# Two streams of batches on one core: another order of the streams on every engine, and other places for the fillers of TensorE

## The chip, the cores and the metric

The kernel runs on one core of one Trainium2 chip. The metric is the device time of one execution in microseconds. The core has a matrix engine (TensorE, PE in the profile, its weight loads PEld), a vector engine (VectorE, DVE), an engine for functions of one argument (ScalarE, ACT), a general engine (GpSimd, POOL) and SyncE (SP), which issues the transfers (DMA). Each engine runs its own list of instructions strictly in order and waits on semaphores that other engines raise. A wait in one list therefore holds everything behind it in that list.

## The reference

Eight batches of 512 tokens with 128 features go through six steps with a residual each: a feed-forward layer of low rank, softmax attention with 16 heads of 8, the same feed-forward layer again; then a mixture of experts (a shared one and eight routed ones, the best two by a router), an attention by a second-order Taylor map of exp with 16 heads, and the mixture of experts again.

```python
x = x + 0.5 * _L0_ffn_ref(_layernorm(x), ...)     # part A: norm, low, up0, down0
x = x + _L0_attn_ref(_layernorm(x), ...)          # part A: qkv0, max, shift, exp, pv0, turn, out0
x = x + 0.5 * _L0_ffn_ref(_layernorm(x), ...)     # part A
x = x + 0.5 * _L1_ffn_ref(_layernorm(x), ...)     # part B: split, router, gate, route, expert
x = x + _L1_attn_ref(_layernorm(x), ...)          # part B: qk1, v1, sq, den, recip, num, scale, out1
x = x + 0.5 * _L1_ffn_ref(_layernorm(x), ...)     # part B
```

## The kernel before

**The steps.** A batch goes through part A (the first three lines) and then through part B. Each part is a fixed list of steps, `ORDER_A` and `ORDER_B`. A step is a piece that each engine does its share of; an engine that has no share in a step skips it. In part A: `load` (DMA), `stat`, `centre` and `norm` make a layer norm (VectorE computes statistics, GpSimd the scale, VectorE centres, TensorE transposes, ScalarE copies); `low`, `up0`, `down0` are the low-rank layer (ScalarE computes gelu in `up0`; `down0` 1 and 3 end in a sum on VectorE, L960); `qkv0` makes queries and keys, which SyncE lays out by DMA; `pad0` copies them masked. The attention has four groups of ten units. `max` n computes scores (TensorE) and their maxima (VectorE, L1009), `shift` g turns the maxima of a group into an offset that goes by DMA into the queries, `exp` n computes the scores again and their exponential (ScalarE, L816), GpSimd cuts the future off, `pv0` g multiplies by the values, `turn` g transposes and divides. `out0`, a norm, and the low-rank layer end part A. Part B: `take` copies the batch from where part A left it, `stat`, `centre`, `split` make the norm in two halves of 16 bits, `router`, `gate`, `route`, `expert` 0 to 7 are the first mixture, `qk1`, `v1`, `pad1`, then eight pairs of heads with five `sq` units, a `den` and a `num` each (ScalarE squares, L860; GpSimd cuts and adds), `recip`, `scale`, `out1`, and the second mixture (`split` 2, `router` 1, `gate` 2 and 3, `route` 1, `expert` 8 to 15), `store`.

**The streams.** There are two streams, L and R, each with its own half of the buffers and four of the eight PSUM banks. L: A1 does part A of seven batches, one after the other, and then B1 does part B of one. R: A2 does part A of one batch, then B2 does part B of seven. So at the start both do part A, in six turns L does part A of one batch while R does part B of another, and at the end both do part B. A batch made by A1 goes to B2 by two buffers (`mid_next`, `mid_after`): `take` of R's turn i waits until `down0` 3 of A1's batch i is done, although it takes the batch before. `load` of A1's next batch waits for the same `down0` 3. Within part A three banks serve as a ring, in part B two: a step's product waits until the bank that it fills has been read by the engine that reads it.

**The order.** On each engine, `LOOP` has a string of 1864 letters; `weave` reads it from left to right and takes the next step of L or of R. That order is the program of the engine; nothing is decided at run time.

```python
rest = {side: iter(part) for side, part in parts.items()}
return [(side, next(rest[side])) for side in turns]
```

**The fillers.** `WARM` gives for some steps a number of products of the identity with itself, 128 x 128 in float32 (two instructions each), whose result is overwritten. `warm` (L1181) issues them on TensorE after the step has got its bank and before it waits for its operand. Only the steps norm, split, low, up0, down0, qkv0, max (unit 0 of a group), shift, exp (unit 0), out0, router and scale have a place for them. Before, 401 fillers stand at 63 places.

In steps of one of the steady turns (B2's third batch), TensorE's order before is, with R's steps in brackets:

```
[take stat0 centre0 split0] pad02 max7-9 [router0 gate0] pad03 shift0 max10 [gate1] max11-13 [route0 expert0] exp0
[expert1] max14 [expert2-4] exp1 [expert5-6] max15 [expert7] exp2 max16 ... exp5 max19 [stat1 centre1 split1] shift1
exp6 [qk1] max20 exp7 max21 [v10] exp8 max22 ... exp12 max26 pv00 exp13 max27 exp14 [pad10 sq0-1] max28 exp15 max29
[v11] shift2 [sq2] ... [sq6] max35 exp22 max36 pv01 [sq7] ... exp32 pv02 ... [num2] pv03 [sq20-21] turn3
[sq22 den3 recip0 sq23-24 num3 scale0 sq25] stat2 centre2 norm2 [sq26-27] out0 [scale1 den4 ... scale3] stat3 centre3
norm3 [sq31-32] low1 [den5 sq33] up02 [sq34 out10] up03 [num5] down02 [sq35-36] down03 [sq37 ... num7 scale4-5]
load stat0 centre0 norm0 [scale6-7] low0 [out11] up00-1 down00 [stat2 centre2 split2] down01 [router1 gate2] stat1
centre1 norm1 [gate3] qkv0 [route1 expert8-10] pad00 max0-1 [expert11] max2 [expert12] pad01 max3 [expert13-15] max4-6
```

The functions below read these tables.

Of the kernel before, what the change touches and what calls it, by code (L numbers as in the profile page):

```python
# [143 lines left out]
def turns_of(body):  # L144
# [38 lines left out]
            RLLLLRRLLLLLRLLRRRRRRRLLRLRLLLLLLLLRRRLLRLLLRLLLLLLLLLLLLLLRRLRLLRLRLLLRLLRRLLRLRRLLLLRRRLLLLLLLRRLR
            LLRRLRRLLLRRLRRLRLLRRLLLLRLRRLLLRRLLLRRLRRRRRRRRLLLRRLRRRRRRRRLLLRRLRRLRRLRLRRLRRRRRRRRRRLLLLRRLRLLL
            RRRLRRLLLRLRRRRLLLRLRRRRLLLLLRRRRRLLLLRRLLLRLLLRRLRLRRRLRRLRLLLLLLLLRRRLLRLLLRLLLLLLLLLLLLLLRRRLLLRL
            RLLRLLRRLLRLLRRLRLLLRRLLLLRLLRLLRLRLRRRLLRLRLRRLLRLLRLLRLRLLRLLRRLLLRLRRLRRRRRRRRLLLRRLRRRRRRRRLLLRR
            LRRLRRLRLRRLRRRRRRRRRRLLLLRRLRLLLRRRLRRLLLRLRRRRLLLRLRLLRRRLLLRRRRRLLLLRRLLLLRLLLRRRLRRRLRRLLRLLLLLL
# [1298 lines left out]
```

## Time and profile before

| what | value |
|---|---|
| median of 3 runs | 1450.77 us (1449.39 to 1452.67) |
| span of the profiled execution, first to last instruction | 1445.7 us |
| mean granted clock of TensorE over it, as a share of full speed | 0.980 |
| instructions of TensorE, products and weight loads each | 10866 |
| filler instructions among the products | 802 |

Times in the rows are microseconds from the start of the span unless a mean in nanoseconds is named. The profiled execution is one execution; the median is that of runs without a profile. A product's length in a row includes its way through the engine, so that products that follow each other overlap in the rows. A row of a stretch has its two ends, its length, then the busy time of PE, PEld, DVE, ACT and POOL with the number of instructions in brackets, the granted clock, the share of the DMA engines and GB/s; a row of one line alone has that line's engine only. A row of a timeline has start, length, engine, line, operation, operands and count, and in square brackets the idle time before it and what ended it.

### The profile page before, as it was taken

What the parts mean: (1) busy time and instruction counts of PE and PEld (TensorE: products, weight loads), DVE (VectorE), ACT (ScalarE), POOL (GpSimd) and SP (SyncE); (2) the same over time, 40 slices, a digit from 0 to 9 for tenths busy, and PEclk for the clock granted to TensorE, in tenths of its full rate; (3) what the DMA queues carried; (4) which work ended last, traced back from release to release, by engine and by line L of the source; (5) the groups of instructions that cost most, each with busy time, mean ns of one, the idle gap of its engine ahead of it and who ended that gap; (6) DMA issues with size and microseconds to landing.
All of it is one profiled execution on the core that took longest, in us unless ns stands there. A gap on an engine that the chain in (4) does not pass through costs nothing. (4 is left out here: it accounts for less than half of the span.)

```text
span 1445.7 us, 28280 instructions
## 1 busy us (share of the span) xinstructions
PE 1288.7 (89%) x10866; PEld 777.4 (54%) x10866; DVE 945.8 (65%) x2923; ACT 724.3 (50%) x1245; POOL 439.5 (30%) x763
## 2 busy tenths in 40 slices
...
GB/s 121 44 2 2 8 23 37 9 9 14 10 52 2 9 18 13 45 1 9 22 9 45 2 9 23 1 52 2 8 30 1 45 1 1 1 52 45 2 2 16
DMA packets 37207, 28.85 MB, mean 20 GB/s; under 512 B 7960, under 2 KB 36304, under 8 KB 37072
## 3 DMA queue, kind: packets, MB, share of 16 engines
...
## 5 line engine op out<-in xcount | busy, mean ns | idle before, releaser
L1009 DVE TENSOR_REDUCE left<-bank 128x4 f32<-128x512 f32 x280 | 184.6, 683 | 29.8 <-PE bank L1273 28.0
L860 ACT ACTIVATE right<-bank 128x512 f32<-128x512 f32 x280 | 158.5, 596 | 82.8 <-PE bank L1383 73.6
L816 ACT ACTIVATE left<-bank 128x512 f32<-128x512 f32 x280 | 160.3, 598 | 78.4 <-PE bank L1294 76.9
L730 POOL TENSOR_SCALAR_AFFINE_SELECT left<-left 128x512 f32<-128x512 f32 (+1 forms) x144 | 83.0, 591 | 330.1 <-ACT left L816 295.9
L1207 PE MATMUL bank<-right,pairs 128*128 128x512 f16 x588 | 158.0, 391 | 13.6 <-DVE right L1088 6.7
L750 POOL TENSOR_SCALAR right<-right 128x1024 f32<-128x1024 f32 x168 | 152.6, 908 | 14.7
L730 POOL TENSOR_SCALAR_AFFINE_SELECT right<-right 128x256 f32<-128x256 f32 (+1 forms) x240 | 99.4, 426 | 151.5 <-ACT right L860 141.9
L1271 PE MATMUL bank<-left 128*128 128x512 f16 (+1 forms) x448 | 118.2, 312 | 29.5 <-DVE left L1009 21.6
L1109 DVE SCALAR_TENSOR_TENSOR right<-bank,right 128x128 f32<-128x128 f32 x448 | 125.9, 343 | 11.8 <-PE bank L1359 6.8
L1409 PE MATMUL bank<-right 128*32 128x256 f32 (+3 forms) x1792 | 133.1, 435 | 0.0
L1359 PEld LDWEIGHTS bank<-ew,right 128*128 128x128 f32 x896 | 114.1, 191 | 27.7 <-DVE right L1098 13.0
L1359 PE MATMUL bank<-ew,right 128*128 128x128 f32 x896 | 120.5, 278 | 8.8 <-DVE right L1098 6.3
L835 ACT ACTIVATE right<-bank 128x512 f32<-128x512 f32 x112 | 66.1, 597 | 109.3 <-PE bank L1207 108.5
L1294 PE MATMUL bank<-left 128*128 128x512 f16 (+1 forms) x448 | 104.5, 306 | 17.8 <-DVE left L1009 13.8
L719 POOL TENSOR_TENSOR right<-right,epsilon 128x4 f32<-128x4 f32 x25 | 5.4, 216 | 364.1 <-DVE right L923 364.1
L1184 PE MATMUL bank<-ident 128*128 128x128 f32 x802 | 107.4, 287 | 2.5 <-DVE left L1009 1.3
L1184 PEld LDWEIGHTS bank<-ident 128*128 128x128 f32 x802 | 100.1, 199 | 17.3 <-issue 9.3
L1383 PE MATMUL bank<-right 96*128 96x512 f16 x448 | 97.4, 301 | 5.1 <-ACT right L860 3.2
L1273 PE MATMUL bank<-negmask,identb 128*128 128x128 bf16 x512 | 98.9, 226 | 0.0
L1207 PEld LDWEIGHTS bank<-right,pairs 128*128 128x128 f16 x588 | 52.3, 100 | 73.2 <-DVE right L1088 13.1
L1409 PEld LDWEIGHTS bank<-right 128*32 128x32 f32 x1792 | 53.8, 109 | 64.8 <-issue 61.3
L1271 PEld LDWEIGHTS bank<-left 128*128 128x128 f16 x448 | 45.0, 100 | 69.8 <-DVE left L1009 27.2
...
## 6 DMA issues: line engine op xcount, KB each, us to landing
...
```

The source lines that it names most:

```text
L730: return pool.affine_select(out=v, in_=v, compare_op=ALU.is_ge, fill=fill, base=0, pattern=[[0, heads], [1, P]], channel_multiplier=-1)
L750: pool.tensor_scalar(v, v, 1.0, 1.0, ALU.mult, ALU.add).then_inc(h.masked1, 1)
L816: act.activation(h.probs[:, g % 2, u * S:(u + 1) * S], ps[:, :], ACT.Exp).then_inc(h.act, 1)
L860: act.activation(h.wts[:, p % 2, u * S:(u + 1) * S], ps[:, :], ACT.Square, bias=1.0, scale=FEAT ** -0.5).then_inc(h.act, 1)
L1009: dve.tensor_reduce(h.bmax[:, u * NT:(u + 1) * NT], ps[:, :].rearrange("p (b k) -> p b k", k=P), AX.X, ALU.max).then_inc(h.dve, 1)
L1109: last = dve.scalar_tensor_tensor(out=dst[:, t, :], in0=ps[:, t * P:(t + 1) * P], scalar=h.comb[:, t, e:e + 1], in1=h.acc[:, t, :], op0=AL ...
L1184: mm(ps[:, 0:P], ident[:, :], ident[:, :], start=True, stop=True)
L1207: done = mm(out, left, right, start=first, stop=last)
L1271: mm(ps[:, c0:c0 + n_keys], h.q0a[:, g, qt * P:(qt + 1) * P], h.kpad0[:, g * GH + j, 0:n_keys], start=True, stop=False)
L1294: last = mm(ps[:, c0:c0 + WIDTH[kt]], h.kpad0[:, g * GH + j, kt * P:(kt + 1) * P], h.q0a[:, g, kt * P:S], start=True, stop=True)
L1359: last = mm(ps[:, t * P:(t + 1) * P], h.hexp[:, e % 2, t * P:(t + 1) * P], ew2[:, e, :], start=True, stop=True)
L1409: last = mm(h.num[HD1 * j + c:HD1 * j + c + 32, kt * P:S], h.v1[:, kt, hd * HD1 + c:hd * HD1 + c + 32], h.wts[:, p % 2, c0:c0 + WIDTH[kt]] ...
```

## The change

All five strings of `LOOP` are replaced, with the same number of letters of each kind, and so is `WARM`: 318 fillers at 48 places. No step, no instruction but the fillers, no wait and no buffer is changed. On TensorE the order passes from one stream to the other 620 times (807 before), on VectorE 442 (467), on ScalarE 413 (491), on GpSimd 184 (176), on SyncE 35 (31). The new strings repeat themselves from turn to turn nearly letter by letter.

```diff
 WARM = {
-    ("A1", 0, "up0 1"): 6, ("A2", 0, "down0 0"): 8, ("A1", 0, "low 1"): 6, ("A2", 0, "out0"): 4,
-    ("A1", 0, "down0 2"): 4, ("A1", 1, "norm 0"): 19, ("A1", 1, "low 0"): 4, ("A2", 0, "down0 3"): 4,
-    ("A1", 1, "max 0"): 28, ("B2", 0, "split 2"): 2, ("B2", 0, "router 1"): 6, ("A1", 2, "exp 0"): 2,
-    ("B2", 1, "split 2"): 2, ("B2", 1, "router 1"): 4, ("B2", 2, "split 0"): 4, ("A1", 3, "up0 1"): 2,
...
-    ("B1", 0, "split 0"): 3, ("B2", 6, "split 1"): 7, ("B1", 0, "scale 0"): 5,
+    ("A1", 0, "low 0"): 2, ("A1", 0, "down0 0"): 4, ("A2", 0, "down0 0"): 4, ("A1", 0, "max 0"): 34,
+    ("A1", 0, "shift 0"): 5, ("A2", 0, "max 0"): 2, ("A2", 0, "shift 0"): 5, ("A1", 0, "norm 2"): 18,
+    ("A1", 0, "out0"): 2, ("A2", 0, "up0 2"): 5, ("A1", 0, "down0 2"): 4, ("B2", 0, "split 0"): 22,
+    ("B2", 0, "router 0"): 5, ("A1", 1, "down0 0"): 4, ("B2", 0, "split 1"): 2, ("A1", 1, "shift 3"): 2,
+    ("A1", 1, "down0 2"): 2, ("B2", 1, "split 0"): 22, ("B2", 1, "router 0"): 5, ("A1", 2, "down0 0"): 4,
+    ("B2", 1, "split 1"): 2, ("A1", 2, "shift 3"): 2, ("A1", 2, "down0 2"): 2, ("B2", 2, "split 0"): 22,
+    ("B2", 2, "router 0"): 5, ("A1", 3, "down0 0"): 4, ("B2", 2, "split 1"): 2, ("A1", 3, "shift 3"): 2,
+    ("A1", 3, "down0 2"): 2, ("B2", 3, "split 0"): 22, ("B2", 3, "router 0"): 5, ("A1", 4, "down0 0"): 4,
+    ("B2", 3, "split 1"): 2, ("A1", 4, "shift 3"): 2, ("A1", 4, "down0 2"): 2, ("B2", 4, "split 0"): 22,
+    ("B2", 4, "router 0"): 5, ("A1", 5, "down0 0"): 4, ("B2", 4, "split 1"): 2, ("A1", 5, "shift 3"): 2,
+    ("A1", 5, "down0 2"): 4, ("B2", 5, "split 0"): 22, ("B2", 5, "router 0"): 5, ("A1", 6, "down0 0"): 4,
+    ("B2", 5, "split 1"): 2, ("A1", 6, "shift 3"): 2, ("A1", 6, "down0 2"): 4, ("B1", 0, "router 1"): 7,
 }

 LOOP = {
     "all": {
         "pe": """
-            LLLLRRRRLRLLRLRLRRLLLLRRRRLLLLLLLLLLLLLLLLLLRRRRRRRRRRRRLRLRRLRRRLLRRLRRLRLRRLLLRRRLLRRRLLLLRLLLRRLL
-            RLRLRLRLLLRLLRRRLLLRRRLLRRLRLRRLRLRLLRLLLLRRLLRRLLLRRLLLLRRLLRLRRLRRRLLLRLRRRLRLRRLLRRLLLLRLLLLRRLLL
-            RRRLRRRRRRRLLLRRRLRRRRLLLLRRRLRLLLRRRRLLLLLRLLRLLRRLLLLLLLLLLLLLLLRRRRLLRRLLLLRLLLRRLRRLRRRRLLRLLLLL
...
+            RRRRLLLLLRLLLLRRRLLLRLLLLLLLRRRLLRLLLLLLLLLLLRRRRRRRRRRRRRRRRRRLLLLRRRLLRRLLLRRRLLLRRRLLLRRLLLLRRRRL
+            LLRRRLLRRRLLRRRLRRRLLLLRRRLLLRRRLLLLRRRRLRRLLLRRLRRRLLRLRLLRRRRRRRRRRLLLRRRRRRLLLRRRRRRLLLRRRLLRLRLL
+            RRLLRLLLLLLLLRRRLLLLRLLLLLRRRRRRLLLLRLRLLLRRRRRRLLLLRLRRRRRRRRRLLLRRRLRRLLLLRRRRRRRRRRRRRRRRRRRLLRRL
+            LLLRRRRRRRLLLRRRLLRRLLRRRRLLRRRRLRRLLRRLLRRLLLRRLLLRRLLRRLLLRRRLLLRRLLLLLRLLLRLRLLLLLLLRLLLRRLLLLRRL
+            LLRLLLLLLRRRLLLLLLLLLLRRLLLRRLLLRLLLLLLLLLRRRLLLLLRRRLLLRRLRRRRLLLRLRLLRLLRRRRRRRLLLLRLRRRRRRRRRLLLR
+            RRLRRLLLLRRRRRRRRRRRRRRRRRRRLLRRLLLLRRRRRRRLLLRRLLRRRLLRRRRLLRRRRLRRLLRRLLRRLLLRRLLLRRLLRRLLLRRRLLLR
...
         """,
...
```

In steps, the same turn on TensorE after:

```
[take stat0 centre0 split0 router0 gate0] load stat0 centre0 norm0 [gate1] low0 [route0 expert0-7] up00-1 down00
[stat1 centre1 split1] down01 [qk1 v10] stat1 centre1 norm1 qkv0 [pad10 sq0-1 v11 sq2-3 pad11 v12 sq4 pad12 v13 sq5
pad13 sq6-7 den0 sq8-9 num0] pad00 max0 [sq10-11] max1-2 pad01 max3 [sq12 den1 sq13-14 num1 sq15-16] max4-6 [sq17 den2]
pad02 max7 [sq18-19 num2] max8-9 [sq20-22 den3] pad03 shift0 [recip0 sq23-24 num3] max10 [scale0 sq25] max11-12 [sq26]
max13 exp0 [sq27 scale1 den4] max14 exp1 max15 [sq28-29] ... [num6] max31 exp18 max32 exp19 max33 exp20 max34 exp21
[den7 recip1 num7] max35 exp22 max36 pv01 exp23 max37 exp24 max38 exp25 max39 [scale4-5] shift3 turn1 exp26 [scale6-7]
exp27-29 [out11] exp30-32 pv02 exp33-35 turn2 exp36 [stat2 centre2 split2] exp37-39 pv03 turn3 [router1 gate2-3] stat2
centre2 norm2 [route1 expert8] out0 [expert9-12] stat3 centre3 norm3 [expert13] low1 [expert14] up02-3 [expert15]
down02-3
```

and VectorE's order around the beginning of a turn, after: `... [expert15] down03 [store take stat0] load stat0 [centre0] centre0 [split0 router0 gate0-1 route0 expert0-1] norm0 low0 ...`. On SyncE, `store` of a batch of R stands ahead of `load` of A1's next batch.

## Rows read from the trace of the kernel before

**Rows 1.** The page: busy time and share of each engine; the filler products' group.
```profile
PE 1288.7 (89%) x10866; PEld 777.4 (54%) x10866; DVE 945.8 (65%) x2923; ACT 724.3 (50%) x1245; POOL 439.5 (30%) x763
...
L1184 PE MATMUL bank<-ident 128*128 128x128 f32 x802 | 107.4, 287 | 2.5 <-DVE left L1009 1.3
```

**Rows 2.** Busy us of each engine in three stretches (length first, count in brackets).
```profile
0.00:196.00 196.00, 157.75 (x1229) 102.69 (x1229) 138.74 (x378) 82.52 (x145) 38.28 (x84) 0.97 0.12 36
374.10:1078.30 704.20, 634.41 (x5361) 380.88 (x5361) 463.66 (x1442) 363.69 (x622) 217.13 (x369) 0.98 0.07 18
1262.50:1445.70 183.20, 172.17 (x1557) 101.21 (x1555) 103.61 (x330) 91.04 (x161) 72.54 (x121) 1.00 0.09 23
```

**Rows 3.** The filler products of L1184 alone in the same three stretches.
```profile
0.00:196.00 196.00, 38.14 (x282) 0.97 0.12 36
374.10:1078.30 704.20, 44.14 (x325) 0.98 0.07 18
1262.50:1445.70 183.20, 6.84 (x56) 1.00 0.09 23
```

**Rows 4.** Eight stretches of the turn from 550.5 us, all engines.
```profile
550.50:561.80 11.30, 9.27 (x68) 6.09 (x66) 10.66 (x30) 4.74 (x7) 0.73 (x2) 0.85 0.08 24
561.80:577.70 15.90, 14.64 (x108) 11.49 (x107) 13.82 (x58) 8.79 (x13) 0.00 (x0) 1.00 0.00 1
577.70:599.50 21.80, 17.82 (x129) 8.89 (x127) 17.45 (x46) 12.29 (x22) 4.08 (x7) 0.92 0.12 31
599.50:644.30 44.80, 44.25 (x454) 21.70 (x452) 20.33 (x59) 32.69 (x63) 27.63 (x47) 1.00 0.09 22
644.30:653.50 9.20, 7.18 (x59) 4.55 (x55) 6.51 (x19) 3.89 (x7) 3.70 (x6) 1.00 0.00 0
...
676.10:702.90 26.80, 25.12 (x199) 17.71 (x192) 18.58 (x56) 9.77 (x16) 4.69 (x9) 1.00 0.00 1
702.90:719.70 16.80, 14.89 (x107) 11.47 (x104) 15.58 (x66) 6.55 (x10) 0.00 (x0) 1.00 0.16 44
719.70:723.90 4.20, 2.18 (x21) 1.80 (x21) 4.04 (x14) 0.00 (x0) 0.00 (x0) 1.00 0.26 78
```

**Rows 5.** The fillers alone in three of these stretches.
```profile
550.50:561.80 11.30, 1.72 (x12) 0.85 0.08 24
...
644.30:653.50 9.20, 2.05 (x16) 1.00 0.00 0
...
676.10:702.90 26.80, 6.82 (x52) 1.00 0.00 1
```

**Rows 6.** Timeline, VectorE and SyncE's queue, 495 to 501 us: start, length, row.
```profile
495.99 0.69 DVE L960 SCALAR_TENSOR_TENSOR mid_after<-bank,left 128x512 f32<-128x512 f32 x1 [4.70 <-PE bank L1243]
...
496.71 0.38 SPq L643 DMA_DIRECT2D left<-x_dram  x1
...
499.56 0.87 DVE L920 BATCH_NORM_STATS2 left<-left 128x6 f32<-128x128 f32 x4 [2.88 <-DMA left<-x_dram]
...
500.47 0.38 DVE L923 BATCH_NORM_AGGREGATE left<-left 128x2 f32<-128x6 f32 x4
```

**Rows 7.** Timeline of TensorE from expert 7 to sq 0, 929 to 951 us.
```profile
929.12 1.11 PE L1359 MATMUL bank<-ew,right 128*128 128x128 f32 x8
...
935.49 1.11 PE L1192 MATMUL bank<-ident,right 128*128 128x128 f32 x4
...
938.12 1.47 PE L1207 MATMUL bank<-right,pairs 128*128 128x512 f16 x6
...
950.90 0.38 PE L1383 MATMUL bank<-right 96*128 96x512 f16 x1
```

**Rows 8.** Timeline of TensorE: turn 3 of A1 and A2, last product of A1.
```profile
132.20 0.66 PE L1313 MATMUL bank<-ident,left 128*128 128x128 f32 x4
...
143.56 0.65 PE L1313 MATMUL bank<-ident,right 128*128 128x128 f32 x4 [0.82 <-DVE right L1026]
...
155.80 1.16 PE L1243 MATMUL bank<-v,left 128*128 128x128 f32 x8 [0.72 <-ACT left L785]
```

More of the change, by code:

```diff
@@ L183 @@
[L183 to L187, printed above, removed]
@@ new lines @@
+            RLLLLLLLRLLLRRLLLLLLRLLLRRLLLRLLRLLLLLLLLLRRRRLLLLLLLLLRRLLLRRLLLRLLLLLLLLLRRRLLLLLRRRLLLRRLRRRRLLLR
+            LRLLRLLRRRRRRRLLLLRLRRRRRRRRRLLLRRRLRRLLLLRRRRRRRRRRRRRRRRRRRLLRRLLLLRRRRRRRLLLRRLLRRRLLRRRRLLRRRRLR
+            RLLRLLRRRLLLRRLLLRRLLRRLLLRRRLLLRRLLLLLLLRLLLRLLRLLLLRLLLRRLLLLRRLRLLLLLLLLRRRLLLLLLLLLLRRLLLRRLLLRL
+            LLLLLLLLRRRLLLLLRRRLLLRRLRRRRLLLRLRLLRLLRRRRRRRLLLLRLRRRRRRRRRLLLRRRLRRLLLLRRRRRRRRRRRRRRRRRRRLLRRLL
+            LLRRRRRRRLLLRRLLRRRLLRRRRLLRRRRLRRLLRLLRRRLLLRRLLLRRLLRRLLLRRRLLLRRLLLLLRLLLRLRLLLLLLLRLLLRRLLLLRLLL
@@ new lines @@
+            LLLLLRLRRRRLLLLLLLLLLRRLLLRRLLLRLLLLLLLLLRRRLLLLLRRRLLLRRLRRRRLLLRLRLLRLLRRRRRRRLLLLRLRRRRRRRRRLLLRR
+            RLRRLLLLRRRRRRRRRRRRRRRRRRRLLRRLLLLRRRRRRRLLLRRLLRRRLLRRRRLLLRRRRRRLLRLLRRRLLLRRLLLRRLLRRLLLRRRLLLRR
+            LLLLLLLRLLLRRLLLLLLRLLLRRLLLLLLRRLLLRLLLRLLRRLLLLLLLLLRRLLLRRLLLRLLLLLLLLLRRRLLLLLRRRLLLRRLRRRRLLLRL
+            RLRLLLRRRRRRRLLLLRLRRRRRRRRRLLLRRRLRRLLLLRRRRRRRRRRRRRRRRRRRLLRRLLLLRRRRRRRLLLRRLLRRRLLRRRRLLRRRRLRR
+            LLRRLLRRLLLRRLLLRRLLRRLLLRRRLLLRRLLLLLRLLLRLLRLLLLLLRLLLRRLLLRRLLRLLLLLLLLRRRLLLLLLLLLLRRLLLRRLLLRLL
@@ new lines @@
+            LLLRRRRRRRRRRRRRRRRRRRRRRRRRLLRRRRLLLRRRRLLLLLLRRRRLLRRRLLLLLLLLLLLRRRRRRLLLLLLLLLLLLLLLLLLLLLLLLLLL
+            RRRRRRRRRRLLLLLLLLLLLRRRLLRRRRLLLLLLLLRLLLLRLLLLLLLRRLRRRLLRLRLRRRLLRLLLRLRRRLLRLRRRRRRRLLRLLLRRRRRR
+            RRLLRLLLRRRRRRRRRRRRRRLLLLLLLLLLLLLLRRRRRRRRRRRRRRRRRRRRRRRRRLLRRRRLLLRRRRLLLLLLRRRRLLRRRLLLLLLLLLLL
+            LLRRRRRRLLLLLLLLLLLLLLLLLLLLLLLLLLLRRRRRRRRRRLLLLLLLLLRRRLLRRRRLLLLLLLLRLLLLRLLLLLLLRRLRRRLLRLRLRRRL
+            LRLLLRLRRRLLRLRRRRRRRLLRRLLLRRRRRRRLLRLRRLLRRRRRRRRRRRRLLLLLLLLLLLLLLRRRRRRRRRRRRRRRRRRRRRRRRRLLRRRR
@@ new lines @@
+            LLLRRRRLLLLLLRRRRLLRRRLLLLLLLLLLLLLRRRRRRLLLLLLLLLLLLLLLLLLLLLLLLLRRRRRRRRRRLLLLLLLLLLLRRRLLRRRRLLLL
+            LLLLRLLLLRLLLLLLLRRLRRRLLRLRLRRRLLRLLLRLRRRLLRLRRRRRRRLLRLLLRRRRRRRRLLRLRRLLRRRRRRRRRRRRLLLLLLLLLLLL
+            LLRRRRRRRRRRRRRRRRRRRRRRRRRLLRRRRLLLRRRRLLLLLLRRRRLLRRRLLLLLLLLLLLRRRRRRLLLLLLLLLLLLLLLLLLLLLLLLLLLR
+            RRRRRRRRRLLLLLLLLLLLRRRLLRRRRLLLLLLLLRLLLLRLLLLLLLRRLRRRLLRLRLRRRLLRLLLRLRRRLLRLRRRRRRRLLRLLLRRRRRRR
+            RLLRLRRLLRRRRRRRRRRRRLLLLLLLLLLLLLLRRRRRRRRRRRRRRRRRRRRRRRRRLLRRRRLLLRRRRLLLLLLRRRRLLRRRLLLLLLLLLLLL
@@ new lines @@
+            LRRRRRRLLLLLLLLLLLLLLLLLLLLLLLLLRRRRRRRRRRLLLLLLLLLLLRRRLLRRRRLLLLLLLLRLLLLRLLLLLLLRRLRRRLLRLRLRRRLL
+            RRLLLLRRRLLRLRRRRRRRLLRLLLRRRRRRRRLLRLLLRRRRRRRRRRRRRRLLLLLLLLLLLLLLRRRRRRRRRRRRRRRRRRRRRRRRRLLRRRRL
+            LLRRRRLLLLLLRRRRLLRRRLLLLLLLLLLLRRRRRRLLLLLLLLLLLLLLLLLLLLLLLLLLLRRRRRRRRRRLLLLLLLLLLLRRRLLRRRRLLLLL
+            LLLRLLLLRLLLLLLLRRLRRRLLRLRRLRRRLLRRRRLLLRRLLLRRLRLRRLLRRLRLLRRRRRLRLRLRLLLLLRRLLRRRRRRLRRRRRRLLLLLL
+            LLLLLLLLRRRRRRRRRRRRRRRRRRRRRRRRRRRRRLLLLLLLLLLLLLLLLLLLLLLLLLRRRRLLLLRRRRLLLLRRRLLLLLLLRRRRRRLLLLLL
@@ new lines @@
+            RRLLRRRRLLRRRRLLLLLLLRRRRRLLRRLLLLRRRRLLRRLLRRLLRRLLRRRRRRLLRRRRRRRLLRRRRRRRLLLLLRRRRRLLRRRRLLRRRLLL
+            LLLLLLLLLLLLLLRRRRRLLLLLRRRRRRLLLLRLRLLRLLRRRRRRLLLLRLRRRRRRRRRLLLLRRRRRLLLLRRRRRRRRRRRRRRRRRRRRRRRR
+            RRRRRRRRRRRRLLLLLLLLLLLLLLLRRRRRRRRLLLLLRLLRRRRLLLLRRLLRLLRRRLLLLLRRRLLLLLLLLLLRRRLLLLLRLLRLLLLRRLLL
+            LRRLLLLLLRRRLLLLLLLLLLLLLLLLLLLLLLLLLLLLRRRRRRRRRRRLLLLLRRRRRRLLLLRLRRLLLLRRRRRRRLLLLRLRRRRRRRRRLLLL
+            RRRRRLLLLRRRRRRRRRRRRRRRRRRRRRRRRRRRRRRRRRRRRLLLLLLLLLLLLLLLRRRRRRRRLLLLLRLLRRRRLLLLRRLLRLLRRRLLLLLL
```

142 lines of the change are left out of this document (57 added, 85 removed), and 11 rows, old and new, of the table WARM.

## The prediction

> **What bounds the kernel now.** I read the engine table first: TensorE is busy 89% of the span, and one group of it, the filler products, is no work at all: 107.4 us of 1288.7 [rows 1]. So the program's own products take 1288.7 - 107.4 = 1181.3 us and the other 1445.7 - 1181.3 = 264.4 us are open: TensorE waits, or fills a wait. The edit changes no product but the fillers, so I forecast open time alone. Next I cut the span at the places where stream R begins a batch (its split 0). The reader takes, for a stretch, its length less TensorE's busy time [rows 2] plus the fillers in it [rows 3]. The start (to 196 us) has 196 - 157.75 + 38.14 = 76.4 us open, the last stretch 17.9, and the four steady turns from 374.1 to 1078.3 together 704.2 - 634.41 + 44.14 = 113.9, or 28.5 in a turn of 176.0. A turn's own products are (634.41 - 44.14) / 4 = 147.6 us: one batch through part A and one through part B. VectorE is busy 116 us of such a turn, ScalarE 91, GpSimd 54 [rows 2]; none of them sets a turn's length, though each sets waits.
>
> Then the same cut inside one turn, from 550.5 us on [rows 4, 5]. The interleaved middle, from sq 0 to scale 0, is 44.8 us long and has 0.55 us open. The open time lies where a chain through VectorE, GpSimd or a DMA has too little of the other stream beside it: 3.75 us from split 0 to expert 0, 3.98 from expert 7 to sq 0, 2.02 + 2.05 = 4.1 around scale 0, 1.68 + 6.82 = 8.5 from num 7 to expert 8, 1.3 in the first experts and 1.9 in the second, 2.1 from there to the next split 0. That is 26.1. The order of the streams decides how long these chains stand bare, so this table is what I redo.
>
> **The change part by part.** No instruction but fillers is added or removed. Fillers go from 401 to 318 products, two rows each. They stand ahead of a wait, so as long as they are shorter than it they cost nothing and their loss gives nothing; if all 83 stood outside waits, they would be worth 166 x 0.134 = 22 us by [rows 1]. I take nothing, since they are counted as open time. A change of function costs ScalarE a table load; counting such changes along its order gives 56 before and 55 after: nothing. What moves is the phase. Before, A's maxima run beside B's first experts, and A's tail and next head beside num 3 to the second experts. After, both streams begin a batch at one place, A's head lies beside B's first experts, its maxima and exponentials beside sq/den/num, its tail beside the second experts. A steady turn after, in open time, place by place:
>
> (i) *The common beginning.* A's last product is followed at once by take, split 0 and router 0 on TensorE, so nothing covers them. VectorE's order is take, R's stat 0, A's load and stat 0, then R's centre 0: A's statistics wait for the DMA, and R's centre 0 is queued behind them. The row of before: down0 3's sum starts at 495.99, the load is issued at 496.71, its statistics start at 499.56 and end at 500.85 [rows 6]; R's centre 0 then takes four instructions of about 0.28 (1.1 us). That puts split 0 about 6.1 us after 495.99, with the product's end and a hop 6.2. GpSimd's part for R runs inside the load's time. On SyncE the load now stands behind the store of the batch; the store waits for expert 15, which is done before down0 3, and costs its issue of 0.4 us inside other waits. Split 0 to router 0 is a copy, a subtraction and hops: 1.5 to 1.7 us as from split 1 to its consumer (936.6 to 938.12, [rows 7]); 1.6. From gate 0 to expert 0 I keep 1.3 of the 3.75 measured. Sum 9.1; bounds 6.5 (R's chain not held by the load) and 12 (the chain waits for A's norm 0 as well).
> (ii) *Experts 0 to 7*, 1.3 before [rows 4], now without maxima in VectorE's queue: 1.0.
> (iii) *Expert 7 to sq 0.* Expert 7's products end at 930.2 and split 1 starts at 935.49 [rows 7]: 5.3 us; between them now stand four up0 and eight down0 0 products, about 2.3 us by 1.47 for six and 1.11 for eight: 3.0 open. Split 1 to qk1 1.5, less down0 1 at 1.1: 0.4. From qk1's first product (938.12) to sq 0 (950.90) 12.8 us [rows 7]; qk1 itself has two groups of six in it and a wait between, some 3.8, so 9.0 are left, covered by v1 0 (1.47), norm 1 (0.7) and qkv0 (about 3: eight products at 1.1 and four of 512 columns in two passes, 2.0 by the six at 1.47): 3.9 open. Together 7.3. Before, VectorE ran maxima ahead of the pads in this chain; I take 1.3 off: 6.0, bounds 4 (as before) and 9.
> (iv) *sq 0 to scale 0.* The first pairs run with little of A beside them, on two banks: 1.5 in place of 0.55. Scale 0 follows den 3 by about 5 us of chain and has 3.1 us of num 3, sq and a maximum in it: 1.7. Sum 3.2; bounds 2 and 5.
> (v) *scale 0 to num 7*, interleaved throughout, some 47 us of products: 0.6 by the share of 599.5 to 644.3 [rows 4], doubled because four and five pairs of maximum and exponential stand alone in it: 1.2. On GpSimd A's first mask (exponential 3) now stands behind R's sq 28, as on TensorE: nothing as long as sq 28 is in time, and pv 0 waits if it is not.
> (vi) *num 7 to expert 8.* Scale 4 to out1, 8.5 us before in part, is now covered by A's last exponentials. Bare are exponential 39 to pv 3 (1.5), pv 3 to turn 3 (0.8), and turn 3 to norm 2: about 4.4 us of head (the 5.3 of [rows 7] less the experts' last sum of some 0.9) with 3.4 us of router 1 and gates in it, 1.0; gates 0.5. Sum 3.8; bounds 2.5 and 6.
> (vii) *expert 8 to A's last product.* 1.9 as before in the experts, gelu to down0 2 1.4, down0 2 to down0 3 0.7: 4.0; bounds 2.5 and 5.5.
>
> Sum 9.1 + 1.0 + 6.0 + 3.2 + 1.2 + 3.8 + 4.0 = 28.3 us a turn. That is what a turn has now (28.5): the search's phase gives back at the beginning what it wins at scale 0 and before expert 8. Six turns: 169.8.
>
> *The start.* After, it ends with both first batches, and the head of A's second is in turn 0. Before, A1 needs 132.20 to 156.96 from turn 3 to its last product, 24.8 us [rows 8], and A2 stands at turn 3 at 143.56 [rows 8] but ends later, because A1's next head is put in. Both tails side by side end near 143.6 + 24.8 - 1 = 167 us. The work in it is 119.6 us to 196 [rows 2, 3] less some 12.5 of the head (norm, low, up, down, qkv0 and seven maxima, an estimate by like products), 107: 60 open, where 76.4 were. *The end*, two B's: 17.9 as measured and 2 for their heads, 20. All: 60 + 169.8 + 20 = 249.8 open, 1181.3 + 249.8 = 1431 us of span. The median of the runs stands 5.1 us above the profiled span (1450.77 against 1445.7), so 1436 us: 1.0% faster, all of it from the start.
>
> **The clock.** From 550.5 to 561.8 the granted clock is 0.85 [rows 4], which is 3.4 us at 1.2 instead of 2.4 GHz, after a place that a turn later (719.7 to 723.9) is half open. The Trainium skill ("TensorE: Matmul & The Clock Gate", section "HAM oscillation — how this bites in real kernels") has it that stalls between bursts send the clock back to half, so that the next burst starts cold; that agrees with this row, and it speaks against a change that makes one bare place longer and has fewer fillers. By it the sum would be that of the third rival below.
>
> **The rivals.** *Slower: the common beginning costs its upper bound.* If (i) and (iii), the bare heads from A's last product to sq 0, cost 12 and 9 instead of 9.1 and 6.0, a turn has 34.2 us open: 6 x 5.9 = 35 more, 1471. For it speaks that both heads are latency alone and that VectorE serves them in one queue; against it that R's take and statistics fit in the load's time. From 2.4 us more a turn than I take (30.7 open) the kernel is slower than before. *Much faster:* with maxima gone from the experts' VectorE queue and all chains at their lower bounds but one or two, 22 us a turn: 6 x 6.3 = 38 less, 1398. For it speaks that the interleaved middle loses almost nothing [rows 4]. *The clock:* one more half-clock stretch of 6.8 us in each turn (3.4 us lost, the size of the one in [rows 4] doubled in length) is 6 x 3.4 = 20: 1456. Fillers in (i), 27 of them, about 6 to 7 us, speak against it; nothing fills the wait before sq 0. *No effect:* the start's 16 us go to the two B's at the end, which begin together: 1451.
>
> **How the numbers follow.** Forecast (1420 to 1447) 0.36; much faster 0.20; clock 0.14; slower 0.20; no effect 0.10. A difference under 0.2% can hardly be told from none. Faster by more than that 0.55 (forecast and much faster, less a little of its upper edge), within it 0.10, slower 0.35. Cases of both signs hold much, so the range takes in the bounds' rivals, 1392 to 1474; the likeliest's own is 1420 to 1447.
>
> **What would show it.** Right: turns of 175 us with about 28 open; a bare stretch of some 8 us after each of A's last products, in which split 0 waits for VectorE's centre 0; less open time around scale 0 and before expert 8; the first split 0 near 173 us. Wrong: turns over 177.5 us, or half-clock stretches before sq 0 in every turn; or maxima that still wait for VectorE in the middle; or a start that ends after 180 us.

## The result, and the profile after

The changed kernel takes 1465.26 us (median of 4 runs, 1463.83 to 1466.51) where the kernel before, beside it on the same chip, takes 1450.08 (4 runs, 1449.17 to 1452.67): ratio 1.0107, 95% interval 1.0090 to 1.0123. It is 1.1% slower; the forecast was 1436 us and faster. The profiled execution took 1465.65 us with a span of 1463.9.

The page of the changed kernel, TensorE's busy time and the filler products (answers to [rows 1]):

```profile
PE 1279.8 (87%) x10700; PEld 750.8 (51%) x10700; DVE 957.4 (65%) x2923; ACT 733.5 (50%) x1244; POOL 440.8 (30%) x763
...
L1180 PE MATMUL bank<-ident 128*128 128x128 f32 x636 | 84.0, 285 | 4.5 <-DVE left L1005 1.6 <-ACT left L787 1.5 <-DVE right L1005 1.2
```

The program's own products take 1279.8 - 84.0 = 1195.8 us, and 1463.9 - 1195.8 = 268.1 us are open. Before it was 1181.3 and 264.4. So over the span the same products take 14.5 us longer and the open time, TensorE's waits and fillers together, hardly moves. The sum hides two movements, though, as the next rows show: by the forecast's cut the start has 19.5 us less open (76.4 to 56.9), and the six turns behind it have 20.4 more (264.4 - 76.4 - 17.9 = 170.1 to 190.5).

The start (to the fillers ahead of the first split 0), the four steady turns and the end, first all engines, then the fillers alone; length, busy us of PE, PEld, DVE, ACT and POOL, granted clock, DMA share, GB/s (answers to [rows 2, 3]):

```profile
0.00:167.40 167.40, 134.96 (x1051) 84.43 (x1052) 120.77 (x318) 76.66 (x134) 34.67 (x75) 0.96 0.12 37
347.60:1071.30 723.70, 635.86 (x5327) 368.48 (x5326) 469.76 (x1448) 367.03 (x620) 218.88 (x372) 0.97 0.06 17
1252.10:1463.90 211.80, 192.88 (x1670) 114.73 (x1670) 127.18 (x420) 106.28 (x180) 75.50 (x127) 0.98 0.07 19
```
```profile
0.00:167.40 167.40, 24.48 (x171) 0.96 0.12 37
347.60:1071.30 723.70, 38.34 (x301) 0.97 0.06 17
1252.10:1463.90 211.80, 1.73 (x14) 0.98 0.07 19
```

A steady turn takes 180.9 us (before 176.0). It has (723.70 - 635.86 + 38.34) / 4 = 31.55 us open and products of (635.86 - 38.34) / 4 = 149.4 us, where [rows 2, 3] gave 28.5 and 147.6. The start has 56.9 open, the end 20.65.

One turn of the changed kernel, cut at the places of the forecast (split 0, expert 0, expert 7, sq 0, den 0, scale 0, num 7, expert 8), and the fillers in the stretches that have any (answers to [rows 4, 5]):

```profile
528.70:541.80 13.10, 11.31 (x90) 8.54 (x88) 9.03 (x32) 3.87 (x6) 3.11 (x6) 1.00 0.08 21
541.80:555.70 13.90, 13.62 (x97) 10.79 (x97) 12.70 (x55) 6.67 (x11) 0.00 (x0) 1.00 0.00 1
555.70:576.00 20.30, 14.52 (x80) 7.80 (x78) 11.94 (x43) 10.75 (x17) 3.10 (x6) 1.00 0.11 27
576.00:589.50 13.50, 7.49 (x31) 2.26 (x31) 5.60 (x14) 7.32 (x13) 4.29 (x7) 0.90 0.35 91
589.50:616.80 27.30, 24.45 (x259) 11.08 (x259) 18.06 (x44) 12.68 (x23) 17.01 (x28) 0.93 0.09 25
616.80:656.40 39.60, 39.02 (x372) 21.36 (x376) 21.49 (x41) 24.35 (x43) 17.51 (x29) 0.96 0.01 2
656.40:687.10 30.70, 27.45 (x272) 14.83 (x264) 21.01 (x60) 14.18 (x25) 8.07 (x14) 1.00 0.01 1
687.10:709.70 22.60, 20.61 (x145) 15.34 (x144) 17.61 (x76) 12.22 (x18) 1.56 (x3) 1.00 0.04 12
```
```profile
528.70:541.80 13.10, 6.32 (x54) 1.00 0.08 21
...
555.70:576.00 20.30, 1.87 (x12) 1.00 0.11 27
...
656.40:687.10 30.70, 0.61 (x4) 1.00 0.01 1
687.10:709.70 22.60, 0.62 (x5) 1.00 0.04 12
```

The eye goes to the fourth row: 13.5 us from sq 0 to den 0 in which TensorE is busy 7.49, with the highest DMA rate of the turn (91 GB/s). Before, the whole middle of 44.8 us had 0.55 us open [rows 4]. What happens there, on SyncE's queue, VectorE, ScalarE and TensorE (timelines of the changed kernel; start, length, row, and in brackets the idle time before it and what ended it):

```profile
569.50 15.39 SPq L682 DMA_DIRECT2D right<-right  x24
...
574.85 1.14 DVE L1121 TENSOR_SCALAR right<-right,pairmask 96x512 f16<-96x512 f16 x4 [4.35 <-DMA right<-right]
...
587.13 1.14 DVE L1121 TENSOR_SCALAR right<-right,pairmask 96x512 f16<-96x512 f16 x4 [2.86 <-DMA right<-right]
...
588.31 1.08 ACT L856 ACTIVATE right<-bank 128x512 f32<-128x512 f32 x2 [4.28 <-DVE right L1121]
...
588.96 0.61 PE L1379 MATMUL bank<-right 96*128 96x384 f16 x2 [4.49 <-ACT right L856]
```

Step qk1 lays q and k out with 24 transfers, which SyncE issues one after another in 15.39 us (0.64 us each). VectorE makes the four padded copies (pad1) as the groups of six land; the last starts at 587.13. ScalarE's square 5 waits for all four of them, because q1h, q1l, k1h and k1l lie in the second half of the weights buffer, which square 5 is the first to overwrite (`if n == NU1: passed.wait_ge(h.kpad1_ready, it * 4 + 4)`). TensorE's square 7 waits for the bank that square 5 drains. TensorE issues no filler products in this wait: squares have no place for them.

The same transfers took as long in the kernel before, and ScalarE's square 5 waited for the last copy there too (2.39 us), but with A's maxima and exponentials beside them TensorE had other work. The SyncE row of before, and TensorE's waits for a square's bank over the whole span (us, times, longest), first before, then after:

```profile
591.97 15.40 SPq L686 DMA_DIRECT2D right<-right  x24
...
PE bank L1383 <- ACT right L860: 3.2, 9, 0.7
```
```profile
PE bank L1379 <- ACT right L856: 26.0, 13, 4.9
```

And the clock. Stretches of the changed kernel's turn around this place and around scale 0 (columns as above), and scale 0's own row:

```profile
584.00:586.60 2.60, 0.39 (x1) 0.10 (x1) 0.28 (x2) 0.03 (x1) 0.00 (x0) 1.00 0.33 82
586.60:593.50 6.90, 4.54 (x26) 1.66 (x30) 2.55 (x9) 2.75 (x5) 1.77 (x3) 0.51 0.19 54
...
600.00:616.80 16.80, 13.95 (x170) 6.71 (x163) 12.68 (x31) 7.67 (x14) 10.97 (x19) 1.00 0.03 9
616.80:620.20 3.40, 3.38 (x13) 1.54 (x13) 3.03 (x5) 1.97 (x3) 0.56 (x2) 0.59 0.00 0
```
```profile
616.82 0.38 PE L1415 MATMUL bank<-right,spread 128*128 128x512 bf16 x1 [2.40 <-DVE right L1142]
```

The granted clock falls within the bare wait and is 0.51 for 6.9 us, the level of 1.2 GHz; behind the wait for scale 0 (2.4 us, also without fillers now) it is 0.59 for 3.4 us. Both come in every one of the four steady turns: the granted clock is 0.50 for 6.8 us from 405.8, 586.7, 767.6 and 948.5 us, and 0.50 or 0.51 for 3.4 us from 436.5, 617.4, 798.4 and 979.2 us.

### The profile page after: what moved, and what is told of

Read it like the earlier page. It is cut to its first block and busy times, and to the rows that moved or that the text cites. A ratio compares the mean times of both kernels' runs of the same rounds, so it can differ in the third digit from the quotient of the medians.

```text
span 1463.9 us, 27953 instructions
## 1 busy us (share of the span) xinstructions
PE 1279.8 (87%) x10700; PEld 750.8 (51%) x10700; DVE 957.4 (65%) x2923; ACT 733.5 (50%) x1244; POOL 440.8 (30%) x763
## 5 line engine op out<-in xcount | busy, mean ns | idle before, releaser
L1203 PE MATMUL bank<-right,pairs 128*128 128x512 f16 x588 | 152.2, 380 | 20.0 <-DVE right L1084 9.4
L726 POOL TENSOR_SCALAR_AFFINE_SELECT left<-left 128x512 f32<-128x512 f32 (+1 forms) x144 | 82.6, 589 | 224.2 <-ACT left L812 213.3
L1405 PE MATMUL bank<-right 128*32 128x256 f32 (+3 forms) x1792 | 137.8, 449 | 0.0
L1267 PE MATMUL bank<-left 128*128 128x512 f16 (+1 forms) x448 | 115.8, 309 | 4.9 <-DVE left L1005 1.5
L1290 PE MATMUL bank<-left 128*128 128x512 f16 (+1 forms) x448 | 100.3, 305 | 2.4 <-DVE left L1005 1.2
L1405 PEld LDWEIGHTS bank<-right 128*32 128x32 f32 x1792 | 52.7, 112 | 71.2 <-issue 69.5
L1180 PE MATMUL bank<-ident 128*128 128x128 f32 x636 | 84.0, 285 | 4.5 <-DVE left L1005 1.6
L1180 PEld LDWEIGHTS bank<-ident 128*128 128x128 f32 x636 | 77.7, 197 | 15.6 <-issue 5.5
L1392 PE MATMUL bank<-right,column 128*32 128x256 f32 (+3 forms) x896 | 79.3, 474 | 0.0
```

The costliest lines, as they stand in the source:

```text
L726: return pool.affine_select(out=v, in_=v, compare_op=ALU.is_ge, fill=fill, base=0, pattern=[[0, heads], [1, P]], channel_multiplier=-1)
L1180: mm(ps[:, 0:P], ident[:, :], ident[:, :], start=True, stop=True)
L1203: done = mm(out, left, right, start=first, stop=last)
L1267: mm(ps[:, c0:c0 + n_keys], h.q0a[:, g, qt * P:(qt + 1) * P], h.kpad0[:, g * GH + j, 0:n_keys], start=True, stop=False)
L1290: last = mm(ps[:, c0:c0 + WIDTH[kt]], h.kpad0[:, g * GH + j, kt * P:(kt + 1) * P], h.q0a[:, g, kt * P:S], start=True, stop=True)
L1405: last = mm(h.num[HD1 * j + c:HD1 * j + c + 32, kt * P:S], h.v1[:, kt, hd * HD1 + c:hd * HD1 + c + 32], h.wts[:, p % 2, c0:c0 + WIDTH[kt]] ...
```

## The experiments

Three theories stood against each other. *Layout*: the loss is the wait for those 24 transfers. *Clock*: what is lost is the half clock behind the waits, whatever the waits are for. *Fillers*: fewer of them, in other places, cost it. Each run is compared with the kernel before on the same chip; the changed kernel's ratio to it is 1.0107.

**1. The four parts moved out of the weights buffer.** Square 5 waits for no padded copy; number 0, the first to overwrite the new place, does.

```diff
-            w16 = h.wts[:, 1, :].bitcast(F16)
+            w16 = h.yT[:, 0:NPAIR // 2, :].rearrange("p a s -> p (a s)").bitcast(F16)
...
-                if n == NU1:
-                    passed.wait_ge(h.kpad1_ready, it * 4 + 4)
...
             def num(h, it, p, step):
+                if p == 0:
+                    passed.wait_ge(h.kpad1_ready, it * 4 + 4)
```

> The changed kernel with q1h, q1l, k1h and k1l moved from the second half of the weights buffer to the first half of yT, so that ScalarE's square 5 no longer waits for the four padded copies (number 0 waits for them instead). Layout theory (the loss is the wait for the layout of q and k, 24 transfers that SyncE issues in 15.4 us and that A's work no longer covers): TensorE's wait before square 7 (4.49 us in turn 2, 26.0 us in 13 waits in all) falls below 1 us a turn, part of the half clock behind it goes, 1434 to 1446 us. If the wait only moves to A's first padded copy, which is laid out behind it on SyncE: 1453 to 1462 us, with a new wait at A's max 0. Clock theory (the half clock of 6.8 us a turn is the loss, whatever stands idle): time follows the clock's stretches, 1440 to 1450 us only if they go. Filler theory (fewer filler products, elsewhere, cost it): 1462 to 1468 us.

1450.77 us, ratio 1.0001 (0.9983 to 1.0018): the whole loss is won back by taking away one wait. It is less than the layout theory gave, since the wait partly moves on, as the second case had it. TensorE's timeline in that kernel:

```profile
579.40 0.90 PE L1379 MATMUL bank<-right 96*128 96x512 f16 x3 [0.18 <-ACT right L846]
...
587.64 0.58 PE L1267 MATMUL bank<-left 128*128 128x512 f16 x1 [3.29 <-DVE left L995]
```

Square 7 no longer waits. But A's max 0 now waits 3.29 us for its own padded copy, whose transfers stand behind the 24 on SyncE (17.3 us in 7 such waits over the span, 1.2 in 2 in the changed kernel). Products fall to 1271.0 - 83.8 = 1187.2 us, open time to 261.4: of the span's 15.3 us, 8.6 are shorter products (the granted clock is 0.983 in place of 0.973) and 6.7 are waits.

**2. The same move in the kernel before.**

> The kernel before with the same move of the four parts. Layout theory: square 5's wait was covered by A's work there (TensorE waits 3.2 us in 9 waits at that line in the whole span), so 1447 to 1452 us. If the wait costs in either order alike: 1425 to 1440 us.

1452.29 us, ratio 1.0014 (0.9996 to 1.0032): nothing. In the old order A's work covers this wait.

**3. Half of the layout issued by GpSimd.** SyncE lays q out, GpSimd k, each with 12 transfers.

```diff
-                    for dst, parts in ((h.q1a, (h.q1h, h.q1h, h.q1l)), (h.k1a, (h.k1h, h.k1l, h.k1h))):
-                        for a, part in enumerate(parts):
-                            sp.dma_start(dst[32 * a:32 * a + 32, n:NPAIR:4, :], part[rows, :, :])\
-                              .then_inc(h.qk1_laid[n], 16)
+                    for a, part in enumerate((h.q1h, h.q1h, h.q1l)):
+                        sp.dma_start(h.q1a[32 * a:32 * a + 32, n:NPAIR:4, :], part[rows, :, :])\
+                          .then_inc(h.qk1_laid[n], 16)
...
+            def lay_k1(h, it, _n, step):
+                pool.wait_ge(h.dve, drained(h, it, step, "k1"))
+                for n in range(4):
+                    for a, part in enumerate((h.k1h, h.k1l, h.k1h)):
+                        pool.dma_start(h.k1a[32 * a:32 * a + 32, n:NPAIR:4, :], part[32 * n:32 * n + 32, :, :])\
+                          .then_inc(h.k1_laid[n], 16)
```

> The changed kernel with the 12 transfers of k's layout issued by GpSimd instead of SyncE; the buffer is as in the changed kernel. Layout theory: SyncE's part takes about 7.7 us (12 of 0.64 us) instead of 15.4, the last padded copy comes up to 7 us earlier, and so do square 5 and A's first padded copy; if GpSimd issues as fast as SyncE, 3 to 6 us a turn, 1425 to 1445 us; if a transfer issued by GpSimd takes over 1.2 us, no gain, 1460 to 1475 us. Clock theory: 1440 to 1460 us as far as the stretches go. Filler theory: 1462 to 1468 us.

1490.28 us, ratio 1.0255 (1.0221 to 1.0290): slower than any case named. GpSimd is fast enough (12 in 6.40 us); the place is wrong. GpSimd works in order, and its order had B's qk1 ahead of A's second normalization, which so far cost nothing, since qk1 gave GpSimd nothing to do. GpSimd's timeline, and TensorE's waits for A's normalized rows (7.5 us in 22 waits in the changed kernel):

```profile
578.12 6.40 POOL L753 DMA_DIRECT2D right<-right  x12 [8.52 <-DVE right L1123]
584.54 0.21 POOL L715 TENSOR_TENSOR left<-left,epsilon 128x4 f32<-128x4 f32 x1
...
PE bank L1197 <- DVE left L935: 56.6, 22, 8.4
```

**4. The changed orders with the filler table of before.**

> The changed kernel's orders with the filler table of the kernel before (the same counts at the same steps). Filler theory: the 14 us come back, 1448 to 1454 us. Layout theory: nothing comes back, as no filler of either table stands at a square: 1462 to 1480 us, slower where the 22 at split 0 are missing and the clock falls there.

1493.89 us, ratio 1.0294 (1.0256 to 1.0332). The filler theory falls in this form: the old table is 28.6 us worse in the new order, so the new table isn't what was lost. That some places lack fillers is another matter (runs 11 and 12). Products take 1299.3 - 106.0 = 1193.3 us, close to the changed kernel's; open time grows by 31.5 to 299.6: 22.0 us of it are additional fillers, and TensorE's idle time grows by 9.5 all the same (1463.9 - 1279.8 = 184.1 to 1492.9 - 1299.3 = 193.6), so on balance they save no wait.

**5. GpSimd's half, placed behind A's normalization.** The code of run 3; in GpSimd's order B's qk1 stands behind A's stat 1 in every turn.

> The changed kernel with k's 12 layout transfers issued by GpSimd as in the run before, but in GpSimd's order they now stand behind A's second normalization (stat 1), which had waited behind them (TensorE's wait for L935: 56.6 us in 22 waits). GpSimd issued 12 in 6.40 us there. Layout theory: both halves are issued in about 7 us instead of 15.4, the four padded copies and square 5 come 4 to 7 us earlier, A's first padded copy too; 3 to 6 us a turn, 1422 to 1444 us, and no half clock behind the squares. If the layout isn't what bounds the squares: 1460 to 1468 us. If GpSimd's place only brings another wait: above 1470 us.

1433.75 us, ratio 0.9876 (0.9847 to 0.9904), 31.5 us under the changed kernel. Both queues issue at once and end in half the time; SyncE, GpSimd and TensorE's square 7 in that kernel:

```profile
555.92 8.05 SPq L682 DMA_DIRECT2D right<-right  x12
...
556.19 6.43 POOL L753 DMA_DIRECT2D right<-right  x12 [2.12 <-DVE right L1123]
...
569.89 0.39 PE L1388 MATMUL bank<-right 96*128 96x384 f16 x2 [0.18 <-ACT right L864]
```

Square 7 waits 0.18 us instead of 4.49. The layout theory's figure (1422 to 1444) holds. The Trainium skill, "Perfetto Trace Analysis", section "DMA Optimizations", says that where generating descriptors holds things up, spreading transfers over the engines that can issue them may help; these rows agree, 15.39 us against 8.05.

**6. Both edits.**

> The changed kernel with both: k's layout transfers on GpSimd behind A's stat 1, and the four parts in yT so that square 5 waits for no padded copy. Layout theory: with the layout done in about 7 us square 5's wait was no longer last, so within 4 us of the run with two queues alone: 1418 to 1444 us. If each takes its own share (14.5 us for the parts apart): 1408 to 1425 us.

1432.64 us, ratio 0.9877 (0.9850 to 0.9903), as run 5: with a fast layout it doesn't matter that square 5 waits for it. The two edits remove the same thing.

**7. Fillers in the bare place.** The waits stay; 8 products ahead of square 0 and 32 ahead of square 6.

```diff
                 ps = fill(passed, h, it, step, "s")
+                warm(h, it, step, ps)
```

> The changed kernel with filler products in the bare place: 8 ahead of square 0 and 32 ahead of square 6 in each of B2's seven turns (at about 0.115 us each 0.9 and 3.7 us, in waits of 1.6 and 4.3 us). The waits stay. Clock theory: the half clock behind squares 0 and 7 (6.8 and 3.4 us a turn) goes, and with it 2 to 4 us a turn: 1436 to 1452 us, granted clock 0.98. If the half clock behind the squares costs nothing because DVE and DMA set the pace there: 1462 to 1468 us. If the fillers push the squares back: above 1468 us.

1470.49 us, ratio 1.0135 (1.0107 to 1.0163), with a granted clock of 0.994 over the span. I had counted a filler as one row; it has two, and takes 0.23 us. So the 32 took 7.41 us where TensorE's wait had been 4.49, and pushed the squares back. Products fall by 30.3 us to 1315.0 - 149.5 = 1165.5, open time grows by 34.5 to 302.6: what the clock gave, the fillers' length took.

**8. The kernel before with two queues.** k's transfers on GpSimd at the time at which SyncE issued them.

> The kernel before with k's 12 layout transfers issued by GpSimd, placed in GpSimd's order where SyncE issued them in the kernel before (between the masks of A's exp 7 and exp 9, 592.0 us in turn 2). Layout theory: A's max, exp and values products cover the 15.4 us there (TensorE waits 3.2 us in 9 waits for a square's bank in the whole span), so 1444 to 1452 us; GpSimd's 6.4 us of issuing may hold A's masks back: up to 1460 us. If a faster layout pays in any order as it did in the changed kernel (31.5 us): 1415 to 1430 us.

1460.06 us, ratio 1.0072 (1.0057 to 1.0088): the edit that wins 31.5 us after loses 10.9 before. The layout isn't awaited there, and GpSimd's 6.49 us of issuing stand ahead of A's masks, for which TensorE's pv 0 now waits (no such wait in the kernel before):

```profile
594.12 6.49 POOL L757 DMA_DIRECT2D right<-right  x12
...
PE bank L1314 <- POOL left L730: 10.7, 6, 2.1
```

**9. Run 5 with GpSimd's last turn mended.**

> The changed kernel with k's layout on GpSimd as in the run of 1433.75 us, but in the last turn GpSimd issues B2's 12 transfers ahead of B1's stat 1 and B1's behind the masks of B2's square 4. In that run TensorE waited 7.3 us for a padded copy and 4.0 us for a mask there, both behind GpSimd's issuing. If these waits were on the path that sets the end: 1423 to 1430 us. If others take their place: 1431 to 1436 us.

1429.20 us, ratio 0.9857 (0.9837 to 0.9876), 4.6 us under run 5; the two intervals overlap (run 5: 0.9847 to 0.9904), so that this difference is not clear of the noise. TensorE and the fillers on its page, the four steady turns, and the fillers in them:

```profile
PE 1264.3 (89%) x10700; PEld 746.2 (52%) x10700; DVE 959.4 (67%) x2923; ACT 733.2 (51%) x1244; POOL 493.0 (35%) x859
...
L1189 PE MATMUL bank<-ident 128*128 128x128 f32 x636 | 82.6, 282 | 4.7 <-ACT left L795 1.7 <-DVE left L1013 1.6 <-DVE right L1013 1.3
```
```profile
341.10:1036.50 695.40, 625.42 (x5326) 365.77 (x5325) 474.29 (x1448) 366.82 (x620) 245.27 (x420) 0.99 0.07 18
...
341.10:1036.50 695.40, 38.33 (x300) 0.99 0.07 18
```

A turn takes 173.85 us, with (695.40 - 625.42 + 38.33) / 4 = 27.1 us open. Over the span the products take 1264.3 - 82.6 = 1181.7 us and 1427.6 - 1181.7 = 245.9 are open. The forecast had turns of 175 to 176 us, 28.3, 1181.3 and 249.8: it fits a kernel with a layout of 8 us. That the products agree too is partly chance, since the granted clock is 0.986 here and was 0.980 in the kernel before.

**10. No fillers.**

> The changed kernel with no filler product at all (636 fewer, 84.0 us of TensorE's time). Clock theory in its general form: the clock falls behind every wait of 5 us and more, above all split 0's 6.2 us and router 0's 1.6 us in each of seven turns; with one more stretch of 6.8 us at half clock a turn, 3.4 us a turn and what the start has: 1485 to 1515 us. If the fillers only fill (no clock behind them): 1460 to 1468 us.

1497.25 us, ratio 1.0328 (1.0308 to 1.0348), 32.0 us over the changed kernel. The products take 1248.5 us, 52.7 more, and 247.4 us are open, 20.7 less. TensorE's engine row, the wait of split 0 in one turn, and the 10.2 us around it and behind it:

```profile
PE 1248.5 (83%) x10064; PEld 700.4 (47%) x10064; DVE 956.0 (64%) x2923; ACT 733.8 (49%) x1244; POOL 441.9 (30%) x763
...
551.05 1.12 PE L1176 MATMUL bank<-ident,right 128*128 128x128 f32 x4 [5.66 <-DVE right L915]
```
```profile
548.40:558.60 10.20, 6.06 (x29) 3.24 (x30) 5.53 (x19) 3.27 (x5) 3.12 (x6) 0.51 0.00 0
```

So the clock does fall at the common beginning when nothing fills it (0.51; in the changed kernel 1.00 there), and the fillers as a whole earn their place; how much of the 32.0 us those at the common beginning save, this run does not tell apart. The 5 us of the expectation is no limit that a run shows: in the changed kernel half clock comes with waits of 4.49 and of 2.40 us.

**11. Half of run 7's fillers**, 4 and 16, which fit in the waits.

> The changed kernel with 4 filler products ahead of square 0 and 16 ahead of square 6 in B2's turns: half of the run of 1470.49 us, where one filler took 0.23 us (64 records, 7.41 us) and not 0.115, so that 40 of them took 9.4 us a turn in waits of 5.6. Now 0.9 and 3.7 us, within the waits, which stay. Clock theory in part (what the waits lose to the half clock behind them comes back, the wait itself doesn't): the half stretches of 6.8 and 3.4 us a turn go, granted clock 0.99, 1440 to 1452 us. If the half clock behind the squares costs nothing: 1462 to 1468 us.

1452.48 us, ratio 1.0015 (1.0002 to 1.0029). With the layout as slow as in the changed kernel, 12.8 us come back through the clock (0.992 over the span, 0.973 in the changed kernel). TensorE's fillers at the bare place, and the stretch behind them, now at the full 2.4 GHz (granted clock 1.00 where it was 0.51):

```profile
581.21 3.84 PE L1194 MATMUL bank<-ident 128*128 128x128 f32 x32 [0.26 <-ACT right L860]
```
```profile
585.60:600.00 14.40, 12.57 (x144) 6.01 (x146) 8.80 (x17) 7.42 (x14) 9.17 (x16) 1.00 0.18 48
```

Products fall by 24.8 us, to 1289.2 - 118.2 = 1171.0. Open time grows by 11.9: 34.2 us of fillers are added, and TensorE's idle time falls by only 22.3 (184.1 to 1451.0 - 1289.2 = 161.8). One new wait in this turn is 1.83 us at max 0 for A's padded copy; where the rest goes was not traced. The clock theory was right about the larger part of the 15 us and wrong about its root: the fillers treat the half clock, run 5 removes the wait that brings it, and wins more than twice as much.

**12. Run 9 with 8 fillers ahead of scale 0**, where the kernel before had some and the new rule puts none.

> The kernel of 1429.2 us (k's layout on GpSimd, placed in its order) with 8 filler products ahead of scale 0 in B2's seven turns: 1.8 us at 0.23 each, in a wait of 2.40 us (15.9 us in 7 waits), behind which the granted clock is 0.83 for 10 us in turn 2. Clock theory in part: the half stretch of 3.4 us behind scale 0 goes, up to 1.7 us a turn of products: 1418 to 1426 us. If those products are covered by other waits: 1427 to 1431 us.

1423.16 us, ratio 0.9809 (0.9788 to 0.9829), the fastest of the twelve: 1.9% under the kernel before, and its interval lies clear of run 9's. The 10 us around scale 0 (its product starts at 596.07 and 595.90), in run 9 and in this run:

```profile
590.00:600.00 10.00, 7.60 (x63) 3.33 (x63) 8.93 (x18) 4.62 (x8) 4.45 (x8) 0.83 0.01 2
```
```profile
590.00:600.00 10.00, 9.28 (x90) 5.19 (x89) 8.90 (x18) 5.43 (x9) 4.50 (x8) 1.00 0.00 0
```

## Why the prediction was wrong, point by point

The sign was wrong and the miss is 29 us. By the profile it is made of four terms: six turns with 268.1 - 56.9 - 20.65 = 190.5 us open in place of 169.8 (+20.7), products of 1195.8 in place of 1181.3 (+14.5), start and end (56.9 and 20.65 in place of 60 and 20, -2.5), and the gap from the span to the median (1.4 in place of 5.1, -3.7). That 1465 lies inside the wide range of 1392 to 1474 is no credit to the sum: the range reached so far for the sake of the slower rivals.

| Step, us open in a turn | predicted | the turn from 528.7 us |
|---|---|---|
| (i) common beginning | 9.1 | 13.10 - 11.31 + 6.32 = 8.1 |
| (ii) experts 0 to 7 | 1.0 | 0.3 |
| (iii) expert 7 to sq 0 | 6.0 | 20.30 - 14.52 + 1.87 = 7.65 |
| (iv) sq 0 to scale 0 | 3.2 | 6.01 + 2.85 = 8.9 |
| (v) scale 0 to num 7 | 1.2 | 0.6 |
| (vi) num 7 to expert 8 | 3.8 | 3.9 |
| (vii) expert 8 to A's last product | 4.0 | 2.6 |
| sum | 28.3 | 32.0 |

**(iv) is the step that failed**, by 5.7 us and beyond its upper bound of 5. Scale 0's own wait was 2.4 where the sum had 1.7; the other 5.0 us are the first pairs, 6.5 where it had 1.5. I took "the first pairs run with little of A beside them" as a matter of two banks, 1.5 us in place of 0.55, and never put the 15.4 us of layout and square 5's wait for all four copies into the sum: in the old order they cost nothing, so no row of the bare places showed them. Runs 1, 5 and 6 show that this wait carries the loss, run 2 that it was covered before. In run 9 the same place costs (8.90 - 7.24) + (25.50 - 22.63) = 4.5 us, inside the bounds; these two stretches of its turn from 515.1 us:

```profile
561.70:570.60 8.90, 7.24 (x30) 2.22 (x30) 7.79 (x19) 7.38 (x14) 5.54 (x10) 1.00 0.43 116
570.60:596.10 25.50, 22.63 (x261) 10.68 (x260) 16.70 (x39) 12.81 (x24) 17.01 (x28) 1.00 0.08 21
```

**"Products 1181.3 us constant" failed too**, by 14.5. The clock rival had the kind of loss: one more stretch of 6.8 us at half clock a turn, because "nothing fills the wait before sq 0". The stretch is there (0.51 for 6.9 us), within and behind the wait at square 7 rather than at square 0, and a second of 3.4 us stands behind scale 0. But the turn of [rows 4] had two of about 3.4 us already (0.85 of 11.3 us, 0.92 of 21.8), so a turn's products grew by only 1.8 us (147.6 to 149.4), where the rival had 3.4. Over the span the granted clock (0.973 after, 0.980 before) is worth at most 1463.9 x 0.027 - 1445.7 x 0.020 = 10.6 of the 14.5 us, as an estimate; the rest belongs to the order itself, and which products it makes longer stays open. I gave this rival 0.14 and had its stretch without the wait that brings it. The Trainium skill ("TensorE: Matmul & The Clock Gate", section "HAM oscillation — how this bites in real kernels") has it that stalls between bursts let the clock fall to half, so that the next burst starts cold; these rows and run 10 agree.

**(iii)** is 1.65 over. The forecast took 1.3 off because VectorE ran maxima ahead of the copies before. But the first copy starts 5.4 us after SyncE's first transfer in both kernels (574.85 - 569.50 after, 597.33 - 591.97 before): the transfers set it, and without the maxima VectorE waits 4.35 us for them.

**(i) held**, and with it the slower rival falls: it had put the loss at the bare heads, (i) at 12 and (iii) at 9, where they came out at 8.1 and 7.65. TensorE's and VectorE's timelines there in the changed kernel, a turn later:

```profile
709.68 5.08 PE L1180 MATMUL bank<-ident 128*128 128x128 f32 x44
715.87 0.66 PE L1188 MATMUL bank<-ident,right 128*128 128x128 f32 x4 [1.11 <-DVE right L927]
```
```profile
713.53 0.87 DVE L916 BATCH_NORM_STATS2 left<-left 128x6 f32<-128x128 f32 x4 [0.71 <-DMA left<-x_dram]
...
714.73 1.08 DVE L927 TENSOR_SCALAR right<-right 128x128 f32<-128x128 f32 x4
```

From 709.68 to 715.87 are the 6.2 us worked out, with R's centre 0 queued behind A's statistics as described, and 22 fillers cover 5.1 of them. (v) and (vi) held within 0.6; (ii) and (vii) were too high by 0.7 and 1.4. The start ended at 167.4 us, as worked out (the first split 0's product starts at 173.65, forecast near 173), and the end had 20.65 for 20. The "much faster" rival needed about 22 us open a turn, which no run reached: run 9 has 27.1. Of the signs of being wrong, turns over 177.5 us came true (180.9), and half-clock stretches in every turn did, though behind square 7 and scale 0 and not "before sq 0".

What stays open is how the two terms share out exactly: run 11 gives 12.8 us back with fillers, run 1 gives 14.5 with one wait less, run 5 gives 31.5, and these overlap, since each wait that goes takes the half clock behind it along and lets the next wait show.
